# Two first tiles taken layer by layer in a stack of four conditional layers

## The diff under test

L1 is done for tile 0 and for tile 1, then L2 of both, then L3 of tile 0, and the repeated part begins at tile 2 with L1. For this tile 1 has rows of its own (second_rows, which holds its x, x1, x2 and x3 in turn) and its own copy of W0 (w0b), and its transposed parts of L1 and L2 lie in xT[2] and xT[0]. Both tiles' x1T and x2T are made by transposes on TensorE. A3 and B3 are loaded before the first W2, and their scales come between those of W1 and W2. ScalarE takes the row bounds of tile 1, which VectorE took before, and two of tile 0's.

```diff
...
-        AT_A1, AT_W1, AT_E, AT_A3, AT_W3 = range(5)
+        AT_A1, AT_W1, AT_A3, AT_E, AT_W3 = range(5)
...
@@ SyncE @@
             load_w1(2)
             load_w1(3)
+            load_second()
             load_b1(1)
             load_b1(2)
+            sp.dma_start(a3raw, A3.rearrange("p k n -> p (k n)")).then_inc(a_loaded[1], 16)
+            sp.dma_start(b3raw, B3).then_inc(b3_loaded, 16)
             sp.wait_ge(ctl_ready, 1)
             load_first_adapter()
-            tile_loads(1)
-            sp.dma_start(a3raw, A3.rearrange("p k n -> p (k n)")).then_inc(a_loaded[1], 16)
-            sp.dma_start(b3raw, B3).then_inc(b3_loaded, 16)
             load_w3()
...
@@ ScalarE @@
             copy_high_transposed(0, 0)
-            high_w1([1, 2, 3])
+            high_w1([1])
+            row_bound(0, 1)
+            high_w1([2])
+            high_part(0, 1)
+            high_w1([3])
+            bound_chunk(0, a3raw, K * N3, (a_loaded[1], 16), over_w3(4), FROM_A3, UNITS - 1)
+            bound_b(P, b3raw, (b3_loaded, 16), over_w3(7), FROM_B3)
+            copy_high_transposed(0, 1)
             high_b(b1raw, b1[:, :], 3 * R1, (b1_loaded, 32), B1_)
+            act.wait_ge(partmax_ready, AT_E * UNITS)
             for c in range(NCHUNK):
                 bound_chunk(c, raw, WN, raw_chunks(0)[c], over_w3(4 + c), c)
             copy_lowT(0)
+            row_bound(1, 0)
             high_part(1, 0)
             high_first_adapter([0])
             copy_high_transposed(1, 0)
-            high_first_adapter([1, 2])
-            high_part(0, 1)
-            high_first_adapter([3])
+            high_first_adapter([1, 2, 3])
             act.drain().then_inc(tile_whi, 2)
-            bound_chunk(0, a3raw, K * N3, (a_loaded[1], 16), over_w3(4), FROM_A3, UNITS - 1)
-            bound_b(P, b3raw, (b3_loaded, 16), over_w3(7), FROM_B3)
+            copy_lowT(1)
+            row_bound(1, 1)
+            high_part(1, 1)
             act.wait_ge(wscale_ready, AT_A3)
             act.wait_ge(partmax_ready, AT_W3 * UNITS)
-            for c in range(NCHUNK):
-                bound_chunk(c, w1raw, WN, (w1_loaded[c], 32), over_w3(4 + c), FROM_W1 + c)
-            copy_high_transposed(0, 1)
+            bound_w3([0])
+            copy_high_transposed(1, 1)
+            bound_w3([1, 2, 3])
+            row_bound(2, 0)
             high_small(AT_A3, a3raw, a3, K * N3, A3_)
             high_b(b3raw, b3[:, HI, :], P, (b3_loaded, 16), B3_)
+            high_part(2, 0)
 
             act.wait_ge(fixed_lo, 2)
+            act.wait_ge(b3_ready, 1)
             high_w3([0])
-            high_part(2, 0)
-            high_w3([1])
             copy_transposed(2, 0)
-            high_w3([2])
-            copy_lowT(1)
-            high_w3([3])
+            high_w3([1, 2, 3])
...
@@ VectorE @@
             split_low(0, 0)
+            dve.wait_ge(wprep_chain, AT_W1 * WLINKS + WLINKS)
+            row_unscale(0, 0)
+            add_x1(1)
             copy_low_transposed(0, 0)
-            fixed_low(AT_W1, w1raw, WN, w1, W1_, whi_ready, 0, wlo_ready)
-            row_unscale(0, 0)
+            low_w1([0, 1])
+            row_scale(0, 1)
+            low_w1([2])
+            split_low(0, 1)
+            low_w1([3])
+            low_rank_max(AT_A3, FROM_A3)
+            copy_low_transposed(0, 1)
             link(nc.vector.tensor_scalar(c1[:, :], wscale[:, W1_:W1_ + 1], winv[:, A1_:A1_ + 1], winv[:, B1_:B1_ + 1],
                                          ALU.mult, ALU.mult))
             make_low(0)
             prepare_b1()
+            low_rank_row(AT_A3)
             add_x2(0)
-            split_scale(1, 0)
-            weight_scale_by_tensor(AT_E, SLOT, 0)
+            low_rank_scale(AT_A3, A3_)
+            low_rank_limit(A3_, least[1], 14)
+            weight_max(AT_E, 0)
+            row_scale(1, 0)
+            row_max(AT_E)
+            weight_scale_of(AT_E, psU[:, CAST_AT:CAST_AT + 1], SLOT)
             split_low(1, 0)
...
+            low_w3([0, 1])
+            add_x3(1, True)
...
+            low_w3([2])
+            choose_experts(0)
+            add_x1(2)
+            low_w3([3])
+            weigh_experts(0)
+            gate_rows(0)
...
+            make_out(0)
+            next_scale(1, n, prior, slot)
...
@@ TensorE @@
+            def layer1_first():
+                pe.wait_ge(xT_ready[0], 16)
+                label_projection(0)
+                for c in range(NCHUNK):
+                    if c == 3:
+                        transposes(0, 1)
+                    pe.wait_ge(whi_ready, c + 1)
+                    pe.wait_ge(wlo_ready, c + 1)
+                    for n in range(HALVES):
+                        product(xT[0], w1, n, blocks_of(c))
+                low_transpose(0)
+                pe.wait_ge(b1_ready, 1)
+                for n in range(HALVES):
+                    low_rank1(0, n)
+                row_over(AT_A3, 2)
+
+            def layer1_second():
+
+                pe.wait_ge(low_ready, 1)
+                pe.wait_ge(xT_ready[0], 32)
+                label_projection(1)
+                cast_over(AT_A3, 2)
+
+                pe.wait_ge(x_ready[1], 1)
+                product(xT_of(0, 1), w1, 0, FIRST)
+                row_over(AT_E)
+                product(xT_of(0, 1), w1, 0, SECOND)
+                cast_over(AT_E)
+                product(xT_of(0, 1), w1, 1, FIRST)
+                transposes(1, 0)
+                product(xT_of(0, 1), w1, 1, SECOND)
+                low_transpose(1)
+                for n in range(HALVES):
+                    low_rank1(1, n)
...
                 for n in range(HALVES):
                     low_rank3(v, n)
+                if first:
+                    next_row(1)
+                    next_cast(1)
...
+            def layer2_second():
+
+                transposes(1, 1)
+                pe.wait_ge(xT_ready[1], 32)
+
+                pe.wait_ge(x_ready[2], 1)
+                for n in range(HALVES):
+                    for k in range(K):
+                        if n == 0 and k == 4:
+                            row_over(AT_W3)
+                        elif n == 0 and k == 6:
+                            cast_over(AT_W3)
+                        elif n == 1 and k == 4:
+                            transposes(2, 0)
+                        last = layer2_block(1, n, k)
                 last.then_inc(l2_done, 1)
...
             over_partitions(AT_A1, 2)
-            layer0(0, 0)
+            layer0(0)
+            layer0(1)
             over_partitions(AT_W1)
             transposes(0, 0)
...
+            layer1_first()
+            layer1_second()
             layer2_first()
-            over_partitions(AT_A3, 2)
-            over_partitions(AT_W3)
-            transposes(0, 1)
-            variant = variant_of(1)
-            layer1(1, 1)
+            layer2_second()
             layer3(0, True)
-            layer2(1, variant, True)
             with pe.Fori(2, NT - 1) as t:
...
```

More of the change, by code:

```diff
@@ L78, in cond_stack_kernel @@
         xin, x1, x2, x3 = (xs[:, i, :] for i in range(4))
+        second_rows = sb("second_rows", [P, D], F32)
+        w0b = sb("w0b", [P, P], F32)
         parts = sb("parts", [P, 2, D], F16)
@@ L280, in is_last, with is_second, rows_of @@
             return isinstance(u, int) and u == NT - 1
+        def is_second(u):
+            return isinstance(u, int) and u == 1
         def x3_of(u):
-            return xin if is_last(u) else x3
+            return xin if is_last(u) else second_rows[:, :] if is_second(u) else x3
+        def rows_of(n, u):
+            return second_rows[:, :] if is_second(u) else (x1, x2, x3_of(u))[n]
         def xT_of(n, u):
+            if is_second(u) and n < 2:
+                return (xT[2], xT[0])[n]
             return xT[0] if n == 2 and is_last(u) else xT[n]
         def on_tensor(n, u):
-            return isinstance(u, int) and (u == 0 or n == 0 and u == 1 or n > 0 and is_last(u))
+            return isinstance(u, int) and (u == 0 or n < 2 and u == 1 or n > 0 and is_last(u))
         def unscale_of(n, u):
-            column = 3 if n == 2 and is_last(u) else n
+            column = 3 + n if is_second(u) else 3 if n == 2 and is_last(u) else n
             return unscale[:, column:column + 1]
@@ L344, in load_first_adapter, with load_second @@
                                  ).then_inc(raw_loaded[c], 16)
+            def load_second():
+                for h in range(2):
+                    rows = slice(h * C, h * C + C)
+                    b = sp.value_load(batch[0:1, 2 + h:3 + h], min_val=0, max_val=B - 1)
+                    sp.dma_start(second_rows[rows, :], x[bass.ds(b, 1)].rearrange("b c d -> (b c) d")
+                                 ).then_inc(second_loaded, 16)
+                    a = sp.value_load(w0id[0:1, 2 + h:3 + h], min_val=0, max_val=NA - 1)
+                    sp.dma_start(w0b[rows, rows], W0[bass.ds(a, 1)].rearrange("a c d -> (a c) d")
+                                 ).then_inc(w0b_loaded, 16)
```

(113 more changed lines are left out.)

88 lines of the change are left out of this document (41 added, 47 removed).

## The program it belongs to

```python
x = x + einsum('bct,bcd->bdt', x, W0[adapter])                       # L0: 64x64 matrix of the adapter
x = x + x @ W1.T + 0.5 * (x @ A1[label]) @ B1.T                      # L1: shared W1, low rank 32 per label
x = x + x @ W2[adapter].T                                            # L2: a 1024x1024 matrix per adapter
logits = x @ Wr.T + 5 * one_hot(language)                            # L3: shared W3, 8 experts of rank 16,
gates = softmax over the top 2 of logits                             #     Wr and the experts' A are one array A3
x = x + x @ W3.T + 2 * sum_e gates[e] * (x @ A[e].T) @ B[e].T
```

## Where the time went without the edit

| | |
|---|---|
| median of 3 runs | 1286.11 us |
| profiled execution: its time | 1284.93 us |
| span of the profiled execution | 1283.1 us |
| TensorE matmul (PE) busy | 1224.1 us, 95% of the span |
| VectorE (DVE) busy | 690.8 us, 54% |
| ScalarE (ACT) busy | 538.2 us, 42% |
| mean granted TensorE clock | 0.989 |

### Its profile

How to read it: one execution, slowest core, us unless ns; L and a number is a source line. 1 busy time by engine, 2 the same in 40 slices (tenths; PEclk the granted TensorE clock), 3 DMA queues, 4 the chain that set the end, 5 groups by cost and what they waited for, 6 DMA issues and landing times.

```text
span 1283.1 us, 22755 instructions
## 1 busy us (share of the span) xinstructions
PE 1224.1 (95%) x6757; PEld 589.0 (46%) x6758; DVE 690.8 (54%) x1687; ACT 538.2 (42%) x614; POOL 44.6 (3%) x71
## 2 busy tenths in 40 slices
PE   3779999999999999999998999999999999999998
PEld 1334444544444444444444444444444444444443
DVE  5864466345646435664764547435546446355462
ACT  4762465125344116534555244126253225162441
POOL 0100000000000000000000000000000000000000
PEclk9879999999999999999999999999999999999999
DMA  7602663436353346635655353445373264464611
GB/s 276 239 1 57 187 196 74 83 74 206 68 183 77 70 100 184 204 66 181 184 129 164 80 182 66 83 113 167 66 204 65 59 187 93 83 197 82 183 32 34
DMA packets 214151, 159.86 MB, mean 125 GB/s; under 512 B 195984, under 2 KB 196112, under 8 KB 204912
## 3 DMA queue, kind: packets, MB, share of 16 engines
q1 hardware_dynamic: 205488, 96.64, 33.6%
q10 hardware_dynamic: 8640, 62.92, 12.8%
HBM read 95.57 MB, written 16.78 MB: 88 GB/s over the span
## 4 chain that ended last, share of the span: by engine, by line
PE 82%; ACT 3%; ACTq 3%; DMA 2%; DVE 2%; issue 2%; DVEq 0%; SPq 0%
PE psY L1269 44%; PE psZ L1402 22%; PE psY L1284 4%; PE psZ L1408 3%; PE psZ L1216 3%; PE psS L1252 3%; DMA x2T<-parts 2%; PE psS L1260 2%; ACTq L565 1%; DVE w L800 1%; ACT parts L506 1%; ACT w L469 1%; ACTq L540 1%; PE psT L1245 0%; DVE parts L872 0%
## 5 line engine op out<-in xcount | busy, mean ns | idle before, releaser
L1269 PE MATMUL psY<-w,x1T 128*128 128x512 f16 x1584 | 353.6, 382 | 0.6 <-DVE w L800 0.6
L1269 PE MATMUL psY<-w,x3T 128*128 128x512 f16 x1488 | 329.9, 379 | 3.5 <-DVE xs L887 3.4
L1402 PE MATMUL psZ<-w,x2T 128*128 128x512 f16 x1296 | 293.2, 379 | 3.0 <-DMA x2T<-parts 3.0
L1269 PEld LDWEIGHTS psY<-w,x1T 128*128 128x128 f16 x1584 | 152.6, 99 | 178.1 <-issue 5.3
L1269 PEld LDWEIGHTS psY<-w,x3T 128*128 128x128 f16 x1488 | 143.0, 98 | 184.6 <-DVE xs L887 14.8
L1402 PEld LDWEIGHTS psZ<-w,x2T 128*128 128x128 f16 x1296 | 122.3, 98 | 146.6 <-issue 4.6
L872 DVE SCALAR_TENSOR_TENSOR parts<-xs,scale,parts 128x1024 f16<-128x1024 f32 x96 | 123.3, 1284 | 102.2 <-ACT parts L506 102.2
L800 DVE SCALAR_TENSOR_TENSOR w<-raw,wscale,w 128x2048 f32 (+1 forms) x64 | 148.0, 2352 | 41.0 <-ACT w L462 41.0
L462 ACT ACTIVATE w<-raw,wscale 128x2048 f32 (+1 forms) x64 | 124.7, 1995 | 63.3 <-DVE wscale L715 52.6
L506 ACT ACTIVATE parts<-xs,scale 128x1024 f16<-128x1024 f32 x96 | 110.2, 1148 | 65.7 <-DVE scale L839 57.1
L513 ACT ACTIVATE x3T<-xs 128x1024 bf16<-128x1024 f32 x30 | 31.7, 1057 | 243.6 <-DVE xs L900 243.6
(11 more groups left out here) (186 smaller groups left out, 794.0 us busy)
## 6 DMA issues: line engine op xcount, KB each, us to landing
raw<-in_W ACTq DMA_DIRECT2D x60, 1024.0 KB, 7.6
xs<-in_x SPq DMA_DIRECT2D x64, 256.0 KB, 3.5
out<-xs SPq DMA_DIRECT2D x62, 256.0 KB, 3.0
w<-in_W SPq DMA_DIRECT2D x8, 1024.0 KB, 8.9
raw<-in_W SPq DMA_DIRECT2D x4, 1024.0 KB, 11.3
w<-in_W SPq DMA_DIRECT2D x64, 16.0 KB, 2.2
w<-in_A SPq DMA_DIRECT2D x1, 640.0 KB, 4.8
w<-in_A SPq DMA_DIRECT2D x1, 544.0 KB, 11.4
```

Of the source, the lines that this page charges most:

```text
L1269: nc.tensor.matmul(psY[:, n * BANK:n * BANK + BANK], xt[:, xp, k, :], w[:, wp, k * D + n * BANK:k * D + n * BANK + BANK], start=(k == 0 an ...
L1402: last = nc.tensor.matmul(psZ[:, cols], xT[1][:, xp, k, :], weights2(v, wp, k, n), start=start, stop=stop)
```

## Timing with the edit

Change in run time: +1.0%.

The changed kernel takes 1298.36 us (median of 4 runs, 1296.24 to 1300.88), the kernel before on the same chip 1286.79 us. The ratio is 1.0101 with a 95% interval of 1.0081 to 1.0121: slower by 1%, some 13 us by this ratio. The span of the profiled execution is 1296.7 us, TensorE is busy for 1229.5 us of it (95%), and its mean granted clock is 0.981.

A forecast was written before the change was run, and what follows sets the result against it. TensorE is full in the repeated part, so only the start, bound mostly by ScalarE and VectorE scaling three matrices, can move. Terms: -16 + 16.5 + 2 + 3 = +5.5 us, giving 1291.5 us, range 1282 to 1302.

The forecast's parts named there:

- More work per matrix: Start, behind W3's last chunk: L2 of tile 1 already done, about 8.5 us of L3 left instead of 24.5, gain 16 us.
- Late matrices: Start, scaling of W2 and W3: W2's last high part 9 us later, W3's last chunk 15 to 17 us later.
- L0 of tile 1 ahead of W1's scale: Start, TensorE's list: this layer standing before W1's scale delays the matrices by another 1 us.
- The copy of lowT: Start, ScalarE's list: tile 0's copy, following W2's bounds, comes about 8 us later and holds L1 of tile 0.
- L2 of tile 1 stops for W3's scale: Start, TensorE: L2 of tile 1 stops in its middle, as W3's bounds wait for ScalarE's copy of x2T; no separate size.
- The seam and the first pass: End of L3: TensorE waits about 2 us for VectorE's output row and next scale; in the repeated part nothing can move.
- The clock: Start: at the clock of 0.76, the added product between dependent steps costs some 3 us more.
- The way to the other side: Start: if lowT's copy and W3's bounds are not delayed, 10 us of gain stay, 1276 us; faster was given 0.2.

## Looking back

### Why the prediction was right, and which of its sizes were off

The forecast was slower by 5.5 us, 1291.5 us with a range of 1282 to 1302; measured were 1298.36 us, 13 us more by the ratio of 1.0101. Direction and mechanism held; the sum was too small by more than half. In what follows, the repeated part is the loop over the tiles, a pass of it goes from one label projection on TensorE to the next, and the seam is the stretch from the end of L3 of tile 0 to the first of them.

**Main cause.** The new order gives TensorE more to do per prepared matrix, but the engines' lists, which are worked off in order, delay the matrices by more than that is worth: W3's last chunk ended 21.0 us later than before, and what the order saves behind it came to 11.8 us, with the seam taken off. The scales of W1, W2 and W3 come late at three places, and the delay goes through to the start of the repeated part, at 138.5 us instead of 129.3. With these three places put right (L0 of tile 1 behind W1's scale, the copy of lowT ahead of W2's bounds, W3's bounds in ScalarE's pauses) and all else as changed, that chunk ended 12.5 us earlier (still 8.5 us later than in the kernel before, which the saving covers), the repeated part began at 125.1 us and the kernel took 1285.99 us, 1.0004 of the kernel before (0.9992 to 1.0016). So these three places are worth the loss of 1%, while order, buffers and the extra work of the change stayed. The kernel does not get faster by it because its first pass is 5.6 us longer than before, which takes back the 4.3 us by which it starts earlier.

Step by step:

- *More work per matrix.* The forecast said that L2 of tile 1, done early, leaves 8.5 us of work behind W3's last chunk instead of 24.5, a gain of 16. From that chunk's end to the repeated part the kernel before took 24.4 us (104.99 to 129.34), the changed one 12.5 (125.98 to 138.50), with the 3.4 us of the seam in it. Gain less seam was forecast as 14 and measured as 11.8.
- *Late matrices: the term that was mis-sized.* The forecast put W3's last chunk 15 to 17 us later. It ended 21.0 us later, and W2's last high part 13.75 us later, not 9. Two of its parts were too small. L0 of tile 1 ahead of W1's scale was put at 1 us; TensorE stood 5.95 us for the load of w0b, then needed 3.75 us at half clock, and W1's row of bounds came 4.2 us later (31.70 instead of 27.47). Moving that layer alone behind the scale began the repeated part 4.8 us earlier. The copy of lowT (a copy of 0.24 us on ScalarE, which the last products of L1 of tile 0 wait for) was put 8 us later; it came 11.3 us later, and W2's scale fell back further, because its row and cast waited on TensorE behind products of tile 1: from W2's last bound to its first high part 11.6 us passed in the changed kernel, 5.7 before. Moving only that copy ahead of the bounds took 5 us off the time and began the repeated part 8.1 us earlier.
- *L2 of tile 1 stops for W3's scale.* That was foreseen, and the trace has the wait of 2.15 us. The cause is plain in ScalarE's list: it stood 5.4 and 4.7 us for tile 1 while W3's bounds, whose data were there, lay behind. With two of them moved into each of those pauses the wait was gone and the repeated part began 2.1 us earlier; the time of that run alone (1.0092 against 1.0101) does not show it.
- *The seam and the first pass.* The forecast had 2 us for the output of tile 0 and the next scale; the pauses are 1.42, 0.38 and 1.22 us, and the rows behind them run at half clock. It also held that only what lies ahead of the repeated part can move, and so put a second cost at nothing: L2 of tile 1 had stood between L3 of tile 0 and the repeated part and covered the store of tile 0 and the loads of tile 3. Now those loads come with the next W2's and TensorE stands 2.2 us ahead of L0 of tile 3. The first pass takes 40.96 us instead of 37.31, with that wait and the half clock behind the seam in it. With the loads of tile 3 moved ahead of the store, that wait was gone and the pass took 39.09 us; on top of the three places the same edit brought 1285.99 down to 1282.57 us, below the kernel before (0.9977, 0.9968 to 0.9986).
- *The clock.* The forecast charged 3 us to it. TensorE was busy for 90.95 us up to the repeated part and 86.56 before; about 1.1 us of that is 16 transposes that a DMA did before (1.06 us for 16 at full clock), so about 3.3 us are slower products. In 25 to 30 us, the end of a stop of 5.95 us and the first products behind it, the granted clock was 0.51 (1.2 of 2.4 GHz), and it was 0.50 in 60 to 65 us, behind a stop of 7.4 us. The Trainium skill's page "TensorE: Matmul & The Clock Gate", section "HAM oscillation — how this bites in real kernels", describes a kernel in which TensorE drops to its lower clock in waits for data and starts each next burst cold; these two rows agree. The clock is not the whole loss: with W3's bounds alone moved the mean granted clock up to the repeated part was 0.94, above the 0.91 of the kernel before, and that part still began 7.0 us later than before. Nor is it a small part of what was won back: with the three places put right, of the 13.4 us by which the repeated part began earlier, 5.4 are less busy time of TensorE (90.95 to 85.55) and 8.0 less idle time. No run here held the clock up while the waits stayed, so its share is read from rows and not tested.
- *Added up.* 21.0 less 11.8 is 9.2 us ahead of the repeated part, where the forecast had 5.5. It counted the clock as a term of its own; the measured lengths have it in them. The first pass adds 3.65 us and the rest 0.8, which makes the 13.6 us between the two spans.

The way to the other side that the forecast named, no delay of lowT's copy and of W3's bounds, 1276 us, was the right place to look, but no run took away these two alone: with both and two more (L0 of tile 1, tile 3's loads) the time came to 1282.57 us. Of the 6.6 us that are left to the forecast's figure, 2.8 are seen in the first pass, which took 40.14 us; where the rest lies is open.

The copy of lowT, whose input was ready at 52.2 us and which ran at 59.17 us, behind four bounds of 1.9 us, shows ScalarE keep the order of its list. The Trainium skill says the same of ScalarE and VectorE ("strict FIFO") on its page "TensorE: Matmul & The Clock Gate", in the section "Architectural detail: the array is 16× 32×32, not 1× 128×128", and for ScalarE the trace agrees.

### What to carry over

When a change moves whole layers against each other, read every engine's list again, entry by entry, with the time at which each entry's inputs are there: a short copy behind 7.6 us of work that nobody waits for yet, work that is ready behind a wait, and a layer that waits for its load ahead of a scale that others need, together cost more here (12.5 us at W3's last chunk) than the reordering won (11.8 us). A step that is moved out of a gap had perhaps been covering something in it (here the output and store of one tile and the loads of another); look for what becomes bare. A single repair of a chain can look smaller in the total time than it is (here 0.9 us, with the marker 2.1 us earlier), so time a marker inside the kernel as well.

### What the runs showed of the hardware

With the three places put right and tile 3's loads moved ahead, TensorE was at half clock (0.50 in 124.5 to 125 us, 1.2 of 2.4 GHz) behind three short pauses: after 1.42, 0.38 and 1.22 us of waiting around two matmuls of 0.22 and 0.17 us the label projection took 1.46 us for what takes 0.84 in the second pass, at 163.53 us of the same run. After one stop of 2.13 us ahead of L2 of tile 1, with dense work in front of it, the granted clock in 95 to 100 us of the changed kernel was 1.00.

The length of a wait did not decide it alone. Ahead of L0 of tile 3 the changed kernel waited 2.20 us and the layer then took 1.96 us, at a clock of 1.00. With one or all of the three places put right it waited 2.00 to 2.56 us there, and the same products took 3.40 to 3.64 us, at 0.52 to 0.56.
